# Mixture-of-experts layers: first-layer weights made the stationary operand and streamed per tile

### What is the reference?

```python
t = rmsnorm(x, norm_scale)
g = einsum('bth,eh->bte', t, gate_w) + gate_b
top_vals, top_idx = top_k(g, 4)
route_w = softmax(top_vals)                              # 4 of 16 experts a token
h = einsum('nh,ech->nec', t_flat, mlp1_w) + mlp1_b       # 192 -> 768
a = swiglu(h)                                            # 768 -> 384
y = einsum('nec,ehc->neh', a, mlp2_w) + mlp2_b           # 384 -> 192
out = x + einsum('neh,ne->nh', y, comb)
```

### Which lines change?

- Layer one: each block of 128 weight columns is the stationary operand and the 128 tokens stream, so the hidden values come out already turned; `turn_a` and `move_a` go, and layer two takes the activation as its stationary operand directly.
- First-layer weights are no longer all held in SBUF. SyncE reads each tile's expert number and loads that expert's weights and bias into a ring of four; a place in the ring is loaded anew once the layer-one matmuls of the tile before in it are done.
- The second-layer weights are loaded ahead in both layers, and the gate weights (and gate bias) before them.
- A token's share is no longer read at an address from a register, but as a product with a one-hot mask and a sum over the experts; the masks are made in `list_tokens`.
- `combine` works on four token tiles at a time for the transposes and two at a time for the bias.

```diff
 def experts(...)
-        w1_flat = w1[:].rearrange("p e c f -> p (e c f)")
+        w1 = sb("w1", [HC + 1, 4, 2, F])
+        w1_in = [sem(f"{tag}w1_in{i}") for i in range(4)]
+        picked = sb("picked", [P, 2, E])
-        actT = sb("actT", [P, 2, AC, P])
-        at_ps = ps("at_ps", [P, AC * P if AC * P > 512 else 512])
+            @block.sync
+            def _(sp):
+                def load(i, r):
+                    if not isinstance(i, int) or i >= 4:
+                        sp.wait_ge(hid_ready, i - 3)
+                    e = sp.value_load(tile_expert[0:1, bass.ds(i, 1)], min_val=0, max_val=E - 1)
+                    sp.dma_start(w1[0:HC, r:r + 1, :, :], d["w1"][:, bass.ds(e, 1)]).then_inc(w1_in[r], 16)
+                    sp.dma_start(w1[HC:HC + 1, r:r + 1, 1, :], d["b1"][:, bass.ds(e, 1)]).then_inc(w1_in[r], 16)
+                for i in range(4):
+                    load(i, i)
+                with sp.Fori(1, tiles // 4) as p:
+                    for r in range(4):
+                        load(4 * p + r, r)
...
-                def layer1(i, par, e, o):
-                    if o == 0:
-                        pe.wait_ge(x_moved, i + 1)
-                        ge(pe, act_ready, i - 1)
-                    for c in range(2):
-                        rows = HC + c
-                        mm = nc.tensor.matmul(hid[par][:, o, 0:FH], xrT[0:rows, par, c, :],
-                                              w1_flat[0:rows, bass.ds(e * (2 * F) + c * F + o * FH, FH)],
-                                              start=c == 0, stop=c == 1)
+                def layer1(i, r, turn):
+                    par = r % 2
+                    pe.wait_ge(w1_in[r], 32 * turn)
+                    pe.wait_ge(x_moved, i + 1)
+                    ge(pe, act_ready, i - 1)
+                    for o in range(2):
+                        for f in range(FH // P):
+                            for c in range(2):
+                                rows = HC + c
+                                mm = nc.tensor.matmul(hid[par][:, o, f * P:(f + 1) * P],
+                                                      w1[0:rows, r, c, o * FH + f * P:o * FH + (f + 1) * P],
+                                                      xrT[0:rows, par, c, :], start=c == 0, stop=c == 1)
+                    mm.then_inc(hid_ready, 1)
                 def layer2(i, par, e):
-                    pe.wait_ge(a_moved, i + 1)
+                    pe.wait_ge(act_ready, i + 1)
                     ge(pe, y_moved, i)
                     for c in range(AC):
-                        mm = nc.tensor.matmul(y_ps[:, 0:C], actT[:, par, c, :], w2_flat[...], ...)
+                        mm = nc.tensor.matmul(y_ps[:, 0:C], act_sb[:, par, c * P:(c + 1) * P], w2_flat[...], ...)
-                def body(i, par, half):
-                    e = expert(i)
-                    layer1(i, par, e, 0)
-                    turn_a(i - 1, 1 - par)
-                    layer1(i, par, e, 1)
+                def body(i, r, turn, half):
+                    par = r % 2
+                    layer1(i, r, turn)
                     turn_x(i + 1, 1 - par, half)
                     layer2(i - 1, 1 - par, expert(i - 1))
...
                 def move_x(i, par):                      # on VectorE
                     dve.wait_ge(x_turned, i + 1)
                     ge(dve, hid_ready, i - 1)
-                    e = dve.value_load(tile_expert[0:1, bass.ds(i, 1)], min_val=0, max_val=E - 1)
-                    nc.vector.tensor_copy(share[:, bass.ds(i, 1)], xr[:, par, bass.ds(e + C, 1)])
+                    nc.vector.tensor_tensor(picked[:, par:par + 1, :], xr[:, par:par + 1, C:C + E],
+                                            t["hot"][:, bass.ds(i, 1), :], ALU.mult).then_inc(picked_ready, 1)
                     nc.vector.tensor_copy(xrT[0:HC, par, :, :], xt_ps[...]).then_inc(x_moved, 1)
-                def move_a(i, par): ...
+                    dve.wait_ge(picked_ready, i + 1)
+                    nc.vector.tensor_reduce(share[:, bass.ds(i, 1)], picked[:, par, :], axis=AX.X, op=ALU.add)\
+                        .then_inc(share_ready, 1)
 def combine(...)
-                for t in range(NT):
-                    ... transpose(turned_ps[0:E, t % 2, 0:P], comb[:, t, :], k["ident"][:])
-                    if t:
-                        bias(t - 1)
+                for q in range(QUARTERS):
+                    for i in range(TQ):
+                        mm = nc.tensor.transpose(turned_ps[0:E, q, i * P:(i + 1) * P], comb[:, q * TQ + i, :], k["ident"][:])
+                    mm.then_inc(turned, 1)
+                for n in range(NT // 2):
+                    ... two bias matmuls into bias_ps[:, n % 4, ...], then_inc(biased, 1)
 def mixture_of_experts(...)
-                ahead = [(w1[0:HC, e, :, :], d["w1"][:, e]) for e in range(E)]
-                ahead.append((w1[HC:HC + 1, :, 1, :], d["b1"]))
-                if early:
-                    ahead += [(early[:, e, :, :], d["w2"][e]) for e in range(E)]
+                ahead = [(wg[:], d["wg"], gate_in)]
+                if "bg" in d:
+                    ahead.append((bg[:], d["bg"].partition_broadcast(P), gate_in))
+                ahead += [(w2[:, e, :, :], d["w2"][e], weights_in) for e in range(E)]
```

More of the change, by code:

```diff
@@ L231, in _, with normalise @@
                 store(B - 1)
-def normalise(nc, k, sem, tag, src, dst, dstT=None, gain=None, shift=None, rms=False, ahead=(), ahead_in=None):
+def normalise(nc, k, sem, tag, src, dst, dstT=None, gain=None, shift=None, rms=False, ahead=()):
     QT = NT // 4
@@ L261, in _ @@
                         sp.dma_start(shift_bc[:], shift.partition_broadcast(P)).then_inc(affine_in, 16)
-                    for to, source in ahead:
-                        sp.dma_start(to, source).then_inc(ahead_in, 16)
+                    for to, source, arrived in ahead:
+                        sp.dma_start(to, source).then_inc(arrived, 16)
             @block.vector
@@ L1346, in _, with route @@
                     mm.then_inc(projected, 1)
-def route(nc, k, sem, tag, d, x, xT, E, K, capacity, tiles, x_rows, t, weight, comb):
+def route(nc, k, sem, tag, d, x, xT, wg, bg, gate_in, E, K, capacity, tiles, x_rows, t, weight, comb):
     G = K if capacity else 1
@@ L1361, in sb @@
             return cx.enter_context(nc.sbuf_tensor(tag + name, shape, dt))
-        wg = sb("wg", [HC, 2, E])
-        bg = sb("bg", [P, E])
-        io_e = sb("io_e", [P, E])
+        io_e, tile_f = t["io_expert"], t["expert_f"]
         io_128 = sb("io_128", [P, NT])
@@ L1383, in route @@
         past = sb("past", [P, tiles, E])
-        tile_f = sb("tile_f", [P, tiles])
         rank_k = sb("rank_k", [P, K, NT])
@@ L1400, in route @@
         acc_total = cx.enter_context(nc.psum_tensor(tag + "acc_total", [P, 512], F32))
-        loads, iotas, rows_kept = sem(tag + "loads"), sem(tag + "iotas"), sem(tag + "rows_kept")
+        iotas, rows_kept = sem(tag + "iotas"), sem(tag + "rows_kept")
         logits_ready, chain, counted_ready, counts_ready, gap_ready, expo_ready = (sem(tag + x) for x in (
@@ L1428, in _ @@
             def _(pe):
-                pe.wait_ge(loads, 32 if "bg" in d else 16)
+                pe.wait_ge(gate_in, 32 if "bg" in d else 16)
                 for i in range(NT):
@@ L1553, in _, with list_tokens @@
                     do(V.tensor_tensor(comb[:], comb[:], prod[:, j], ALU.add))
-def list_tokens(nc, sem, tag, t, comb, x_rows, E, K, tiles, late, late_in):
+def list_tokens(nc, sem, tag, t, comb, x_rows, E, K, tiles):
     with ExitStack() as cx:
@@ L1572, in _ @@
                 sp.dma_start(x_rows[:, C:C + E].rearrange("(a p) e -> p a e", p=P), comb[:]).then_inc(comb_kept, 16)
-                for to, source in late:
-                    sp.dma_start(to, source).then_inc(late_in, 16)
                 sp.wait_ge(comb_kept, 16)
@@ L1595, in do @@
                     link(dve, chain, n, ins)
+                V.tensor_tensor(t["hot"][:], t["io_expert"][:].unsqueeze(1).to_broadcast([P, tiles, E]),
+                                t["expert_f"][:].unsqueeze(2).to_broadcast([P, tiles, E]), ALU.is_equal)
                 dve.wait_ge(used, K)
@@ L1625, in _, with experts @@
                     mm.then_inc(used, 1)
-def experts(nc, k, sem, tag, d, E, F, A, swiglu, tiles, t, x_rows, sums, w1, w2, weights_in, late_in):
+def experts(nc, k, sem, tag, d, E, F, A, swiglu, tiles, t, x_rows, sums, w2, weights_in):
     AC = A // P
@@ L1663, in experts @@
             "x_turned", "x_moved", "hid_ready", "glu_ready", "gate_ready", "act_ready"))
-        lin_ready, mix_ready, a_turned, a_moved, y_ready, y_moved = (sem(tag + x) for x in (
-            "lin_ready", "mix_ready", "a_turned", "a_moved", "y_ready", "y_moved"))
+        lin_ready, mix_ready, y_ready, y_moved, picked_ready, share_ready = (sem(tag + x) for x in (
+            "lin_ready", "mix_ready", "y_ready", "y_moved", "picked_ready", "share_ready"))
```

(103 more changed lines are left out.)

26 lines of the change are left out of this document (4 added, 22 removed).

### What did one profiled run look like?

The page is one execution under the profiler, slowest core; times in us unless marked ns, Lnnn a source line. Parts: engine busy times, 40 slices in busy tenths (PEclk is TensorE's granted clock), DMA queues, the critical chain, the costliest instruction groups (busy, mean ns, idle before and its releaser), DMA issues. The chain is left out here.

```text
span 3469.3 us, 37886 instructions
## 1 busy us (share of the span) xinstructions
PE 2750.9 (79%) x10392; PEld 1307.9 (38%) x10393; DVE 2334.3 (67%) x3007; ACT 1837.5 (53%) x2310; POOL 1518.7 (44%) x979
## 2 busy tenths in 40 slices
PE   7589889889889989797588469947999662688886
PEld 4233333333333333221344347723222131455553
DVE  2599999999989999674665332238777454555554
ACT  0489999999999999465245112222766500111111
POOL 2288888888889888300000024410011100344443
PEclk9699999999999999798689679966999865899997
DMA  2300000000000000220131401214221014222222
GB/s 83 89 24 0 0 0 0 9 0 0 0 0 10 0 0 0 46 57 22 39 94 49 134 14 29 32 48 125 44 44 30 3 38 102 72 34 36 34 36 63
DMA packets 99063, 124.83 MB, mean 36 GB/s; under 512 B 27770, under 2 KB 82872, under 8 KB 97232
## 3 DMA queue, kind: packets, MB, share of 16 engines
q1 hardware_dynamic: 69156, 92.84, 10.2%
q0 software_dynamic: 24320, 27.78, 4.7%
q10 hardware_dynamic: 5484, 2.96, 0.3%
HBM read 86.15 MB, written 38.73 MB: 36 GB/s over the span
## 5 line engine op out<-in xcount | busy, mean ns | idle before, releaser
L782 PE MATMUL mk_total<-mk_buf,ident 128*128 128x512 f32 x2304 | 1051.7, 603 | 160.2 <-ACT mk_buf L628 91.5
L782 PEld LDWEIGHTS mk_total<-mk_buf,ident 128*128 128x128 f32 x2304 | 423.1, 191 | 780.7 <-issue 433.0
L676 DVE SCALAR_TENSOR_TENSOR mk_lowest<-mk_buf,tab,mk_lowest 128x1024 f32<-128x1024 f32 x480 | 617.1, 1286 | 55.6 <-ACT mk_buf L617 32.4
L731 POOL TENSOR_TENSOR mk_buf<-mk_buf,mk_neg_max 128x2048 f32<-128x2048 f32 x144 | 652.2, 4561 | 0.0
L617 ACT ACTIVATE mk_buf<-keys,tab 128x1024 f32<-128x1024 f32 x480 | 565.5, 1226 | 1.9 <-PEq L495 1.9
L1156 DVE TENSOR_REDUCE a_top<-a_slot 128x2 f32<-128x1024 f32 (+3 forms) x384 | 419.6, 1121 | 145.4 <-PE a_slot L1016 103.2
L1098 ACT ACTIVATE a_pt<-a_score 128x512 f32<-128x512 f32 (+3 forms) x768 | 374.6, 563 | 179.4 <-PE a_score L1037 65.4
L1734 PE MATMUL m_e_hid<-m_w,m_e_xrT 96*128 x960 | 363.0, 501 | 41.8 <-DVE m_e_xrT L1789 41.3
L687 DVE SCALAR_TENSOR_TENSOR mk_buf<-mk_buf,tab,mk_snap 128x1024 f32<-128x1024 f32 x288 | 367.3, 1277 | 4.7 <-DVE mk_snap L684 3.7
L624 ACT ACTIVATE mk_buf<-mk_buf 128x2048 f32<-128x2048 f32 x144 | 274.4, 1905 | 94.4 <-DVE mk_buf L687 94.4
L628 ACT ACTIVATE mk_buf<-mk_buf,tab 128x1024 f32<-128x1024 f32 x288 | 312.7, 1133 | 0.4 <-POOL mk_buf L731 0.4
(11 more groups left out here) (305 smaller groups left out, 3222.9 us busy)
## 6 DMA issues: line engine op xcount, KB each, us to landing
m_w<-in_moe_w SPq DMA_DIRECT2D x32, 576.0 KB, 20.7
a_ks<-k_pieces SPq DMA_DIRECT2D x144, 64.0 KB, 2.8
a_qs<-q_pieces SPq DMA_DIRECT2D x132, 64.0 KB, 2.8
q_pieces<-p_piece SPq DMA_DIRECT2D x72, 96.0 KB, 1.9
a_ks<-k_pieces SPq DMA_DIRECT2D x36, 192.0 KB
a_qs<-q_pieces SPq DMA_DIRECT2D x33, 192.0 KB
m_sums<-mk_zeros SPq DMA_DIRECT2D x16, 384.0 KB, 4.7
k_pieces<-p_piece SPq DMA_DIRECT2D x64, 96.0 KB, 1.9
```

Of the source, the lines that this page charges most:

```text
L676: nc.vector.scalar_tensor_tensor(out=out, in0=buf[:, par, j, :], scalar=column(2, ch, g * G + j), in1=lowest[:] if j else snap[:], op0=ALU ...
L731: nc.gpsimd.tensor_tensor(part, part, neg_max[:, par, :].unsqueeze(1).to_broadcast([P, PART, W]), ALU.subtract).then_inc(off_pool, 1)
L782: mm = nc.tensor.matmul(total[par][:, w:w + 512], k["ident"][:], buf[:, par, j, w:w + 512], start=j == 0, stop=False)
```

### How long did it take before?

| what | before |
|---|---|
| time, median of 3 runs (lowest to highest) | 3473.84 us (3467.44 to 3478.78) |
| profiled execution: time, span | 3471.08 us, 3469.3 us |
| busy: PE, DVE, ACT, POOL | 79%, 67%, 53%, 44% of the span |
| first expert layer: first layer-one matmul; tile period near 2095 us | 2041.1 us; 5.42 us, of it 0.66 us from the first of six transposes of the activation to the next layer-one matmul |
| second expert layer, 3120 to 3200 us: PE, DVE, POOL busy; clock; DMA share, rate | 65.6, 43.6, 36.1 of 80 us; 1.00; 0.22, 34 GB/s |
| second expert layer, 3200 to 3280 us: DMA share, rate | 0.23, 35 GB/s |
| loads of first-layer weights, second expert layer, about 2850 to 2890 us | 235 to 246 GB/s, DMA engines 90% busy or more |

### Did it help?

| | before | changed |
|---|---|---|
| time, median (lowest to highest), 4 runs each | 3470.64 us (3460.9 to 3478.78) | 3262.2 us (3258.36 to 3265.5) |
| ratio to before, 95% interval | 1 | 0.94 [0.9372, 0.9429] |
| profiled execution: time, span | 3471.08, 3469.3 us | 3265.5, 3263.7 us |
| second expert layer, first to last output activation (80 tiles) | 2988.1 to 3427.1, 439.0 us | 2918.2 to 3228.2, 310.0 us |
| a tile there (over 79) | 5.557 us | 3.924 us |

The account below looks back on a forecast made before the run. TensorE was taken to set the second expert layer's tile, with the DMA queues nearly full. Savings of 95 + 22 + 40 + 24 - 6 = 175 us gave 3298 us, between 3255 and 3350; faster 0.96.

Parts of the forecast that it names:

- the layer of 16 gated experts: Second expert layer's tile loop: a tile falls from 5.59 to 4.4 us, saving 80 x 1.2 = 95 us.
- two waits and three transposes: Second expert layer, each tile: TensorE waits of 0.52 and 0.47 us and transposes of 0.38 us all fall away.
- 0.2 us a tile: Second expert layer: about 4.2 us a tile from TensorE, but 4.4 us expected because the DMA queues are nearly full.
- The layer of 8 experts: First expert layer's tile loop: six transposes, 0.66 of 5.42 us, go; counted with caution as 0.55 x 40 = 22 us.
- The logits: Before the logits, both layers: gate weights no longer queue behind expert weights; waits of 27 and 15 us go, 40 us counted.
- The combining step: Combining step, both layers: the bias loop in groups ends before the sums arrive, 12 us each, 24 us saved.
- The start of the tile loops: Start of both expert layers: first weights arrive only after the expert table, some 3 us lost a layer, 6 us in all.
- The rival that would have made the kernel slower: Second expert layer: stream and small packets hinder each other, 7 us a tile, 112 us lost, about 3506 us; slower 0.03.

### Why was the prediction right, and where its terms were off?

**The main cause.** The prediction said that TensorE sets the time of a tile in the layer of 16 gated experts, that two waits and three transposes fall away there, and that this is the largest term. That was right. This loop gave 129 us of the 206 us: its 80 tiles went from 439.0 to 310.0 us, 5.557 to 3.924 us a tile. Two causes make it up, each shown by a run. Making the weights stationary (no transposes of the activation, no wait for it before them) brings 1.02 us a tile: the old order with only the masks added takes 4.944 us against 3.924 us. Taking the token's share by masks brings 0.67 us: with the weights stationary and the share read again at an address from a register, a tile takes 4.589 us and the kernel 3309.25 us instead of 3262.2 us. The prediction let the wait for the turned tokens go without saying why; this run shows that the masks remove it.

**The size of that term was too small: 1.2 us a tile forecast, 1.63 us measured.** That is 34 us over the 80 tiles, and it is why the kernel ended at 3262.2 us and not at the 3298 us forecast. Two steps failed.

First, the waits were taken from the idle times in brackets, 0.52 and 0.47 us. They are counted from the modelled end of a matmul record, and such records overlap when nothing waits: in the old layer one a record lasts 0.48 us and the next one starts after 0.33 us. Measured from start to start, the cost is larger. In the kernel before, four layer-one records with a wait behind them took 2.03 us (3144.23 to 3146.26) until the transposes. The same four without a wait took 3147.94 - 3146.64 = 1.30 us until the turn, as this timeline shows:

```profile
3147.94 0.38 PE L1714 MATMUL m_e_xt_ps<-ident,m_e_xr 128*96 128x128 f32 x2
...
3148.16 1.14 PE L1744 MATMUL m_e_y_ps<-m_w,m_e_actT 128*128 x6
```

So by this count that wait cost 0.73 us, not 0.47. Layer two with the wait behind it took 3149.82 - 3148.16 = 1.66 us; in the changed kernel, without one, 3055.67 - 3054.69 = 0.98 us: 0.68 us, not 0.52. With the transposes' 0.38 us that makes 1.79 us. The new layer one gives a little back: its 24 records take 2.68 to 2.77 us from start to start, against 2 x 1.30 = 2.60 us. What remains, some 1.65 us, fits the 1.63 us measured.

Second, the prediction added 0.2 us a tile because the streamed weights would nearly fill the DMA engines. They did (0.90 busy), but with all loads after the first four left out a tile takes 3.918 us instead of 3.924 us, at a DMA share of 0.33. Each load is issued about three tiles ahead (one at 3055.64 for matmuls that start at 3067.48, 11.8 us later), and no wait of TensorE for one shows up.

**The layer of 8 experts:** 22 us forecast, 23.8 us measured. Here layer two is twice as long (twelve records, 2.12 us, against six, 1.14 us) and already covered the wait for the turned tokens, so only the six transposes count. The runs agree: the register read changes nothing there (4.797 us a tile with and without it).

**The logits:** 40 us forecast, 38.6 us measured. The mechanism was right: the gate weights stood behind the expert weights on the same queue. Moving them ahead in the otherwise old kernel gave 43 us by itself, though all 9.4 MB were still loaded there. The difference between 43 and 38.6 us is smaller than the spread of the kernel before (3466.55 to 3483.81 us).

**The combining step:** 24 us forecast, 16.4 us measured. The step that failed is that in groups the loop that adds the experts' bias ends before the sums arrive. In both layers it still ends last, and the sums are added right behind it without a wait. What it costs hangs on the granted clock: in the last layer TensorE runs it at 0.50 and needs 1.28 us for each of eight pairs of token tiles, from 3240.29 to 3249.25 us, and 6.7 us are saved; in the first layer the first five pairs follow one another at 0.65 us, at a clock of 0.95, and 9.7 us are saved. The grouping was not run by itself, so these savings are read from the traces alone.

**The start of the tile loops:** 6 us of loss forecast, 2.1 us measured. The forecast put the loss on the first weights, which arrive only after the expert table. No wait of TensorE for weights shows there. It waits for the first gathered rows, which now take 5.5 us from the start of the gather to the first turn in the second layer (2900.39 to 2905.93), against 2.9 us before (2970.36 to 2973.27); in the first layer it is 5.4 against 2.8 us. The first four weight loads run beside that gather; that they slow it was not tested. In the second layer the first tiles win the time back, in the first layer they don't.

The rival that would have made the kernel slower, small gather and scatter packets and the stream hindering each other until a tile takes 7 us, did not come about: the loop runs at TensorE's own pace.

### What carries over to other kernels?

When a result must be turned only so that the next matmul can use it, swap the operands of the matmul that makes it: the transposes, their copies and the wait before them go together, and weight loads three times as many cost little as long as each is hidden behind a matmul. Price a wait from start to start against the same work without it, not by the bracketed idle time. A read at an address from a register is part of the chain though it has no busy time, and small loads that others wait for belong at the head of their queue.

### What did the runs show of the hardware?

- A float32 weight load of 128 columns overlaps a float32 matmul record of 128 columns. In the changed kernel 24 pairs took 2.68 us (3055.67 to 3058.35), 0.112 us each at the full clock. Pairs whose matmuls have only 16 columns take no less: with the gate weights moved ahead in the old kernel, the first 28 pairs of the logits ran at a clock of 1.00, 0.112 us each from start to start (at 0.50, 63 pairs of the changed kernel's logits took 13.4 us, 0.213 us each). And the matmul is no smaller than the load: records of 384 columns in the old layer one follow one another by 0.325 us, an estimated 0.108 us for 128 columns. One after the other the pairs would take about twice as long. The Trainium skill, "TensorE: Matmul & The Clock Gate", section "The mechanism", says that a weight load overlaps matmuls in flight only when they use different row groups, though a few lines earlier it also lets a load into the background weight buffer run ahead. This trace does not agree with the first of the two: every pair here uses rows 0 to 95 or 96, and the spacing of 0.112 us leaves no room for both in turn. The measurement decides; whether the background buffer is the way, no run here shows.
- Reading a register from SBUF on VectorE cost about 0.8 us between the turn and the first copy (1.35 us with it, 0.53 us without), none of it counted as busy.
- The DMA engines were 0.90 busy at 199 GB/s, with 6 KB rows and indirect gathers and adding scatters side by side, without slowing a loop whose loads were issued about three tiles ahead.
